# Adding eight experts' rows to a copy of the residual stream in DRAM by accumulating DMAs

## The edit

For the first eight experts (DG = 2 groups) the one-hot scatter is gone. SyncE now stores x1 to a second DRAM tensor, `sum_rows`, half a batch at a time. TensorE makes each of the eight experts' outputs with its tokens as the partitions (`row_out`, two products of 128x128 for an expert), VectorE weights them (`expert_rows`), and GpSimd adds the 128 rows of one expert to `sum_rows` by one indirect DMA with an add (`add_rows`). Each add waits for the one before to have landed. The adds stand between the last gathers and the splits in GpSimd's order. When all eight have landed, SyncE reads `sum_rows` back into `hs` by eight DMAs of 256 KB, and VectorE adds the scatter of the other eight experts to that. Group 3's transposes come two experts later than before.

```diff
-        NEXT_ROWS = (2, 1, 1, None)
+        NEXT_ROWS = (2, 1, 3, None)
...
+            def keep_x1(b, hf):
+                sp.dma_start(sum_by_chunk[b][:, hf * W:(hf + 1) * W],
+                             hs[:, b, hf * HALF:(hf + 1) * HALF, :].rearrange("p j d -> p (j d)")
+                             ).then_inc(x1_stored, 16)
...
+            sp.wait_ge(summed, 16 * DE)
+            for n in range(UNITS):
+                b, hf = n // 2, n % 2
+                sp.dma_start(hs[:, b, hf * HALF:(hf + 1) * HALF, :].rearrange("p j d -> p (j d)"),
+                             sum_by_chunk[b][:, hf * W:(hf + 1) * W]).then_inc(sum_read[n], 16)
...
-            for t in range(NG * B):
+            def gather(t):
...
+            def add_rows(e):
+                pool.wait_ge(row_value_ready, e + 1)
+                pool.wait_ge(x1_stored, 16 * UNITS)
+                if e > 0:
+                    pool.wait_ge(summed, 16 * e)
+                pool.indirect_dma_start(
+                    out=sum_rows, out_offset=bass.IndirectOffsetOnAxis(ap=sum_row[:, e:e + 1], axis=0),
+                    in_=row_value[:, e, :], in_offset=None, compute_op=ALU.add,
+                ).then_inc(summed, 16)
...
+            for t in range(9):
+                gather(t)
+            add_rows(0)
+            for t in (9, 10, 11):
+                gather(t)
+            add_rows(1)
+            for t in (12, 13):
+                gather(t)
+            add_rows(2)
+            for t in (14, 15):
+                gather(t)
+            add_rows(3)
+            add_rows(4)
+            remainder(2, 0)
+            remainder(2, 1)
+            add_rows(5)
+            add_rows(6)
+            remainder(3, 0)
+            remainder(3, 1)
+            add_rows(7)
...
+            def row_out(e):
+                s = e % SLOTS
+                pe.wait_ge(hidden_ready, e + 1)
+                pe.wait_ge(in_expert_out[s], 16)
+                if e >= G:
+                    pe.wait_ge(row_value_ready, e - G + 1)
+                for f in range(FH):
+                    ins = pe.matmul(row_out_bank[e % G][:, 0:D], hidden[(e // G) % 2][:, e % G, f, :],
+                                    experts[:, s, 2 * DFF + f * D:2 * DFF + (f + 1) * D],
+                                    start=(f == 0), stop=(f == FH - 1))
+                ins.then_inc(row_out_mm, 1)
...
-                if q == 1 and g >= 1:
+                if 0 <= e - 2 < DE:
+                    row_out(e - 2)
+                if q == 1 and g >= DG + 1:
                     expert_out(g - 1)
-                if q == G - 1 and g >= 2:
+                if q == G - 1 and g >= DG + 2:
                     for n in range(EARLY):
                         scatter(n, g - 2)
...
             for n in range(UNITS - 1):
                 b, hf = n // 2, n % 2
+                dve.wait_ge(sum_read[n], 16)
                 dve.wait_ge(scatter_mm, n + 1)
```

More of the change, by code:

```diff
@@ L62, in adaln_block @@
     PAD = (STEPS - 1) * S
+    DG = 2
+    DE = DG * G
     assert CH == P and D == P and M == 2 and STEPS * S == P and G * CAPACITY == P and W == 512
@@ L68, in adaln_block @@
     norm_rows = nc.dram_tensor("norm_rows", [B * L, D], F32, kind="Internal").ap()
+    sum_rows = nc.dram_tensor("sum_rows", [B * L, D], F32, kind="Internal").ap()
+    sum_by_chunk = sum_rows.rearrange("(b c j) d -> b c (j d)", b=B, j=STEPS)
     norm_by_chunk = norm_rows.rearrange("(b c j) d -> b c (j d)", b=B, j=STEPS)
@@ L101, in adaln_block @@
         half_start = sb("half_start", [P, 1])
+        batch_lane = sb("batch_lane", [P, 1], I32)
+        batch_start = sb("batch_start", [P, 1])
+        sum_row = sb("sum_row", [P, DE], U32)
+        row_weight = sb("row_weight", [P, DE])
         experts = sb("experts", [P, SLOTS, 2 * DFF + FH * D])
@@ L193, in adaln_block @@
         onehot, _ = over(conv, 0, BF16, NG, B, STEPS * CH)
+        row_value, at = over(conv, 0, F32, DE, D)
+        gate_rows, at = over(conv, at, F32, 1, D)
+        gate_rows = gate_rows[:, 0]
+        assert at <= DG * B * STEPS * CH * 2
         picked, at = over(gate_z, 0, F32, NG, B, D)
@@ L255, in adaln_block @@
         scatter_mm, final_ready = sem("scatter_mm"), sem("final_ready")
+        row_out_mm, row_value_ready = sem("row_out_mm"), sem("row_value_ready")
+        x1_stored, summed = sem("x1_stored"), sem("summed")
+        sum_read = [sem(f"sum_read{n}") for n in range(UNITS)]
         out_stored = sem("out_stored")
@@ L272, in adaln_block @@
         last_banks = (scatter_bank[UNITS - 1], scatter_bank[0])
+        row_out_bank = (bank[4], bank[5], bank[6], bank[7])
         FIRST_RSTD = [1, 2, 4, 5]
@@ L320, in load_expert_out @@
                 s = e % SLOTS
+                g = (e - SLOTS) // G
                 if e >= SLOTS and e % G == 0:
-                    sp.wait_ge(eout_mm, (e - SLOTS) // G + 1)
+                    if g < DG:
+                        sp.wait_ge(row_out_mm, G * (g + 1))
+                    else:
+                        sp.wait_ge(eout_mm, g - DG + 1)
                 sp.dma_start(experts[:, s, 2 * DFF:].rearrange("p (f d) -> p f d", f=FH), w3[e]).then_inc(
@@ L337, in _ @@
                     keep_norm(b, hf)
+                    sp.wait_ge(x1_ready, 2 * b + hf + 1)
+                    keep_x1(b, hf)
             sp.wait_ge(xhat3_ready, UNITS - 1)
@@ L341, in _ @@
             keep_norm(B - 1, 1)
+            sp.wait_ge(x1_ready, UNITS)
+            keep_x1(B - 1, 0)
+            keep_x1(B - 1, 1)
             for g in range(SLOTS // G, NG):
@@ L430, in _ @@
                       allow_small_or_imprecise_dtypes=True).then_inc(const_ready, 1)
+            pool.iota(batch_lane[:, :], pattern=[[0, 1]], base=0, channel_multiplier=1)
             pool.iota(lane[:, :], pattern=[[0, 1]], base=0, channel_multiplier=1).then_inc(const_ready, 1)
@@ L460, in _, with remainder @@
                 ).then_inc(picked_first[t] if t < B else picked_in[t // B], 16)
[L461 to L466, removed]
+            def add_rows(e):
[7 more added lines that the diff above has]
+                ).then_inc(summed, 16)
+            def remainder(g, i):
+                pool.wait_ge(hi_ready if i == 0 else mid_ready, g - DG + 1)
+                pool.tensor_tensor(rest, value if i == 0 else rest, parts[:, g, i], ALU.subtract
+                                   ).then_inc(rest_ready, 1)
+            for t in range(9):
[18 more added lines that the diff above has]
+            add_rows(7)
         @block.scalar
@@ L669, in part @@
                 if i == 0:
-                    act.wait_ge(value_ready, g + 1)
+                    act.wait_ge(value_ready, g - DG + 1)
                     act.activation(parts[:, g, 0], value, ACT.Copy).then_inc(hi_ready, 1)
                 elif i == 1:
-                    act.wait_ge(rest_ready, 2 * g + 1)
+                    act.wait_ge(rest_ready, 2 * (g - DG) + 1)
                     act.activation(parts[:, g, 1], rest, ACT.Copy).then_inc(mid_ready, 1)
                 else:
-                    act.wait_ge(rest_ready, 2 * g + 2)
+                    act.wait_ge(rest_ready, 2 * (g - DG) + 2)
                     act.activation(parts[:, g, 2], rest, ACT.Copy).then_inc(lo_ready, 1)
@@ L686, in _ @@
                                ).then_inc(silu_g_ready, 1)
-                if g >= 1 and q == G - 1:
+                if g >= DG + 1 and q == G - 1:
                     part(g - 1, 0)
-                if g >= 2 and q < 2:
+                if g >= DG + 2 and q < 2:
                     part(g - 2, q + 1)
@@ L943, in _ @@
                                     pick[:, q, 0:NG, :], start=True, stop=True)
+                for b in range(B):
+                    ins = pe.matmul(slot_bank[what][32 * b:32 * b + 32, NG * B:NG * B + DE], src[:, :],
+                                    ident[:, 32 * b:32 * b + DE], start=True, stop=True)
                 ins.then_inc(slots_mm, 1)
@@ L972, in expert_out @@
                     pe.wait_ge(in_expert_out[s], 16 * ((g * G + q) // SLOTS + 1))
-                if g >= 1:
-                    pe.wait_ge(value_ready, g)
+                pe.wait_ge(row_value_ready, DE)
+                if g > DG:
+                    pe.wait_ge(value_ready, g - DG)
                 for b in range(B):
@@ L989, in scatter @@
                 dest = dest or scatter_bank[n]
-                pe.wait_ge(onehot_ready, B * (g + 1))
-                pe.wait_ge(lo_ready, g + 1)
+                pe.wait_ge(onehot_ready, B * (g - DG + 1))
+                pe.wait_ge(lo_ready, g - DG + 1)
+                pe.wait_ge(row_value_ready, DE)
                 for k in tiles:
@@ L996, in scatter @@
                                         onehot[:, g, b, j * CH:(j + 1) * CH], parts[:, g, i, b, :],
-                                        start=(g == 0 and k == tiles[0] and i == 0),
+                                        start=(g == DG and k == tiles[0] and i == 0),
```

(40 more changed lines are left out.)

## The computation

```python
def _L0_ffn_ref(hidden_states, router_w1, router_w2, w1, w2, w3):
    ...
    expert_probs = jax.nn.softmax(router_logits.transpose(0, 2, 1), axis=-1)
    expert_weights, token_indices = jax.lax.top_k(expert_probs, cap)
    expert_weights = expert_weights / (expert_weights.sum(-1, keepdims=True) + 1e-09)
    expert_inputs = jax.vmap(lambda h, i: h[i])(hidden_states, token_indices)
    gate = jax.nn.silu(jnp.einsum('becd,edf->becf', expert_inputs, w1))
    value = jnp.einsum('becd,edf->becf', expert_inputs, w2)
    expert_out = jnp.einsum('becf,efd->becd', gate * value, w3)
    weighted = expert_out * expert_weights[..., None]
    ...
        return jnp.zeros((s, d), vals.dtype).at[idx.reshape(-1)].add(vals.reshape(-1, d))
...
h = _layernorm(x, axis=-1) * (1 + cb) + sb
x = x + gb * _L0_ffn_ref(h, ...)
```

## Where the time went without the edit

| what | value |
| --- | --- |
| time, median of 3 executions (lowest, highest) | 207.91 us (207.62, 207.95) |
| time of the profiled execution | 208.07 us |
| its span | 206.3 us |
| busy, TensorE / VectorE / ScalarE / GpSimd | 165.2 / 142.1 / 122.0 / 102.9 us |
| mean granted clock of TensorE | 0.892 |
| share of the chain that ended last: TensorE / ScalarE / GpSimd | 55% / 18% / 8% |

### Its profile

One profiled execution on the slowest core, in us unless ns is written; L12 is line 12 of the kernel. 1 busy time (PEld: TensorE's weight loads), 2 busy tenths in 40 slices (PEclk: granted clock), 3 DMA queues, 4 the chain that ended last, 5 costly groups with the idle time before them and its releaser, 6 DMA issues.

```text
span 206.3 us, 4088 instructions
## 1 busy us (share of the span) xinstructions
PE 165.2 (80%) x1430; PEld 119.6 (58%) x1430; DVE 142.1 (69%) x410; ACT 122.0 (59%) x278; POOL 102.9 (50%) x107
## 2 busy tenths in 40 slices
PE   0768499499599899879999997702687879999994
PEld 0543363245263586479978883101356779999994
DVE  2999819969979558976599985697766564132262
ACT  2277779989998985370569998430425446333100
POOL 4487986926922000294699993000777842433200
PEclk9995879759999999975799999985559999999999
DMA  5978700000000000000111121100116376000064
GB/s 142 394 190 272 245 2 0 0 3 0 0 0 0 3 2 2 0 5 0 51 51 54 51 102 56 51 0 0 38 46 200 101 202 215 25 3 5 0 252 158
DMA packets 12196, 15.05 MB, mean 73 GB/s; under 512 B 2192, under 2 KB 9104, under 8 KB 12176
## 3 DMA queue, kind: packets, MB, share of 16 engines
q1 hardware_dynamic: 11664, 13.75, 20.2%
q0 software_dynamic: 512, 1.05, 2.1%
HBM read 10.59 MB, written 4.19 MB: 72 GB/s over the span
## 4 chain that ended last, share of the span: by engine, by line
PE 55%; ACT 18%; POOL 8%; DVE 7%; issue 5%; DMA 4%; SPq 1%; POOLq 0%; DVEq 0%; ACTq 0%
PE bank L995 10%; PE bank L915 9%; POOL gate_z L457 8%; PE bank L805 6%; ACT xn L475 6%; PE bank L901 4%; ACT xhat L475 3%; PE bank L1014 3%; PE bank L980 3%; PE bank L887 3%; ACT conv L573 3%; PE bank L710 2%; DMA gate_z<-norm_rows,slot_row 2%; DMA y<-in_w_mod 2%; PE bank L833 2%
## 5 line engine op out<-in xcount | busy, mean ns | idle before, releaser
L1091 DVE SCALAR_TENSOR_TENSOR conv<-u,vec,conv 128x1024 f32<-128x1024 f32 x24 | 37.9, 1589 | 8.1 <-ACT conv L573 7.6
L376 POOL TENSOR_TENSOR rstd<-var,minus_half 128x8 f32<-128x8 f32 (+1 forms) x16 | 21.8, 1359 | 19.4 <-DVE var L1076 12.5
L457 POOL DMA_INDIRECT gate_z<-norm_rows,slot_row x16 | 17.0, 1065 | 22.4 <-DVE slot_row L1281 17.8
L995 PE MATMUL bank<-gate_z,conv 128*128 128x128 bf16 x384 | 21.9, 219 | 0.0
L995 PEld LDWEIGHTS bank<-gate_z,conv 128*128 128x128 bf16 x384 | 21.6, 98 | 0.2 <-issue 0.2
L915 PE MATMUL bank<-wout_g,y 128*128 128x128 f32 x128 | 19.8, 318 | 0.5 <-DVE y L1207 0.5
L805 PE MATMUL bank<-xn_t,win_t 128*128 128x512 f32 x32 | 19.1, 712 | 1.0 <-ACT xn_t L500 1.0
L915 PEld LDWEIGHTS bank<-wout_g,y 128*128 128x128 f32 x128 | 18.2, 226 | 2.1 <-DVE y L1207 0.8
L475 ACT ACTIVATE xhat<-hs,neg_shift,rstd 128x128 f32<-128x128 f32 x28 | 11.5, 484 | 10.7 <-POOL neg_shift L378 10.7
L1014 PE MATMUL bank<-gate_z,experts 128*128 128x128 f32 x128 | 17.0, 290 | 0.8 <-issue 0.8
L1014 PEld LDWEIGHTS bank<-gate_z,experts 128*128 128x128 f32 x128 | 15.9, 203 | 1.9 <-issue 1.9
(11 more groups left out here) (196 smaller groups left out, 354.9 us busy)
## 6 DMA issues: line engine op xcount, KB each, us to landing
experts<-in_w SPq DMA_DIRECT2D x48, 128.0 KB, 2.9
norm_rows<-xhat SPq DMA_DIRECT2D x8, 256.0 KB, 2.0
out<-hs SPq DMA_DIRECT2D x7, 256.0 KB, 2.5
xs<-in_x SPq DMA_DIRECT2D x3, 512.0 KB, 5.8
xs<-in_x SPq DMA_DIRECT2D x2, 256.0 KB, 3.7
y<-in_w_mod SPq DMA_DIRECT2D x1, 384.0 KB, 4.4
win_t<-in_w_in_t SPq DMA_DIRECT2D x1, 256.0 KB, 6.0
gate_z<-norm_rows,slot_row POOLq DMA_INDIRECT x16, 2.7
```

The source lines that it names most:

```text
L376: ins = pool.tensor_tensor(r, var[:, kind, b, j0:j0 + n], minus_half[:, 0:n], ALU.pow)
L457: pool.indirect_dma_start(out=picked[:, t // B, t % B, :], out_offset=None, in_=norm_rows, in_offset=bass.IndirectOffsetOnAxis(ap=slot_row ...
L995: ins = pe.matmul(dest[:, k * D:(k + 1) * D], onehot[:, g, b, j * CH:(j + 1) * CH], parts[:, g, i, b, :], start=(g == 0 and k == tiles[0] ...
L1091: dve.scalar_tensor_tensor(out=acc, in0=u[:, m, HALO - s:HALO - s + STEPS, :], scalar=conv_w[:, CONV_TAPS * (m + 1) - 1 - s:CONV_TAPS * (m ...
```

## Measured

Slower: a run takes 5.5% more time than it did.

| | before | after |
| --- | --- | --- |
| time, median | 207.8 us | 220.81 us (218.52 to 223.41) |
| time of the profiled execution | 208.07 us | 219.5 us |
| its span | 206.3 us | 217.6 us |
| ratio to before, 95% interval | | 1.055 (1.049 to 1.061) |
| busy, TensorE / GpSimd | 165.2 / 102.9 us | 154.4 / 109.8 us |

The ratio leaves out the two longest of the four executions after (222.13 and 223.41 us, each over 1.5% above the shortest), so it is smaller than the ratio of the medians.

What follows compares the result with a forecast made beforehand. The bound was the serial chain of adds, then read-back and stores: last landing at 195.5 us, about 2 us to the first read, 12.7 for 4.2 MB, 2.3 closing store, span 212.5; plus 1.8 gives about 214 us, range 209 to 222.

Steps and rivals of the forecast that it cites:

- a serial chain of adds on GpSimd: On GpSimd, in place of 192 scatter products: eight adds of 3.0 us make 24 us, the first three overlapping with gathers.
- TensorE's saving: Scatter on TensorE: 192 of 384 products go, 10.8 us; TensorE, done near 201 us, waits for nobody and sets nothing.
- The price of one add: Each add on GpSimd: at least a gather's 0.30 us of issue and 2.7 us to landing, so 3.0 us.
- The splits' end: Group 3's splits: end only slightly before the earlier 192.97 us, as removed TensorE work makes up for the late start.
- the late group 3: Group 3's start: three adds before gather 15 delay it at least 3.7 us, to about 173.5 us instead of 169.88.
- the eighth add: Behind the last remainder on GpSimd: issued at about 192 us, landing at about 195.5 us.
- The tail: After the last add lands: about 2 us to the first read, 12.7 us for 4.2 MB, 2.3 us of closing store.
- the closing store: At the kernel's end: 2.3 us (206.3 - 203.99), added after the 12.7 us for reads and stores.
- The sum: Whole kernel: span ends at 212.5 us; 1.8 us between span and time gives about 214 us.

## Looking back

### Why the prediction was right, and which of its terms were too small

The prediction was 214 us, 209 to 222, slower; measured were 220.81 us, ratio 1.055 (1.049 to 1.061) to 207.8 us. The mechanism was the one that it named: a serial chain of adds on GpSimd, and only behind the last of them 2.1 MB read back and 2.1 MB stored.

**The main cause.** The eight accumulating DMAs cost about 16.7 us, and the rest of the change gains about 5. With the adds left out, and everything else kept (the copy, its stores, the reads), the kernel took 202.51 us, in one execution, against 207.78 us before. With the adds kept and only the read-back left out it took 211.51 us, a ratio of 1.020. In ratios, 1.055 - 1.020 gives about 7 us that the reads cost because they are last; 1.020 - 0.975 (202.51/207.78) gives about 9.5 us by which the adds delay group 3's gathers and splits, and with them TensorE. The adds wait for each other's landing, and they share GpSimd's queue, which runs in order, with the gathers and the splits, so each add is late or makes a split late. Moving them in that order gains little: all gathers first took 218.88 us (ratio 1.057), all adds ahead of the splits 217.18 us (1.045).

**TensorE's saving is real and off the path: right, but TensorE does wait.** The prediction let 10.8 us of scatter vanish without effect, with TensorE done near 201 us and waiting for nobody. Its busy time fell by 10.8 us, from 165.2 to 154.4; that both figures are the same is chance, because the scatter alone fell by 9.1 us (21.9 to 12.8), part of it at a lower clock, and other products came and went with the change. The profile after shows it idle for 2.11 and 2.88 us before its scatters, and its last products, which wait for VectorE's sums, end at 206.17 us.

**The price of one add: a term that was mis-sized.** It was put at 3.0 us, the gather's 0.30 us of issue and 2.7 us to landing, as a lower bound, and then used as the price. Two adds back to back, at 188.61 and 192.65 us, stand 4.04 us apart, and two others, at 174.30 and 179.62 us, 5.32 us. GpSimd is busy 1.6 us with one, against 0.98 us with a plain indirect write, and the last landed after 4.54 us. With plain writes in place of the adds, landing in 2.25 us, the kernel took 215.26 us. That is close to the 214 predicted, but not because the chain then ran as predicted: the eighth write landed at 198.22 us, where the prediction had 195.5. The Trainium skill, page "DMA: Bandwidth & Descriptors", section "Anatomy of one DMA — SWDGE (gpsimd) path", gives a fixed cost of about 2.0 us plus the bytes over 436e3 per us; for 64 KB that is an estimate of 2.15 us. The plain write agrees with it at 2.25 us to landing; the accumulating one does not, with 3.26 and 4.54 us.

**The splits' end: wrong by 5 us, the largest error.** The prediction let them end slightly before 192.97 us, because less TensorE work would make up for the late group 3. They ended at 197.96. Group 3 started at 176.19 us, not 173.5: each of the three adds ahead of its last gather held GpSimd's queue for 1.9 us instead of 1.24, and the first of them waited 3.88 us for its rows, a wait that the prediction had left out. The shorter work did make up some time: from group 3's transposes to the last split's end it took 23.1 us before and 18.7 us without the adds. But 3.0 of these 4.4 us were lost again, a second thing that the prediction had left out: group 3's split, whose input was ready at 191.01 us (the profile has ScalarE's first part from 190.38 for 0.63 us), sat on GpSimd behind an add that was itself waiting for the one before, and ran only at 194.21 us. So the eighth add was issued at 197.45 us and landed at 201.98, where 192 and 195.5 were predicted: about 5.5 of the 6.5 us are the late issue, and 1.0 is the longer landing.

**The tail: right in sum.** From the last landing to the end of the span 17.0 us were predicted (2.0 until the first read lands, 12.7 for 4.2 MB at 330 GB/s, 2.3 for the closing store); it took 217.6 - 201.98 = 15.6 us. VectorE had the first read 2.6 us after its issue. All the rest, the closing store included, took 13.0 us, about what the 4.2 MB were to take, so the 2.3 us added for that store were too much.

**The sum.** A landing 6.5 us too late and a tail 1.4 us shorter than predicted give a span of 217.6 us instead of 212.5, and for this profiled execution 219.5 us instead of 214. The two errors have opposite signs, so the total came out somewhat nearer than its terms.

**The waits between the adds are not the loss by themselves.** With a DRAM tensor for each add, and so without those waits, the kernel took 218.87 us (ratio 1.058), because the last add was still behind the last split. With the waits kept and all adds ahead of the splits, GpSimd waited 13.3 us for five landings, and the last add was issued at 193.81 us. Either hold is enough to keep the last add late. With one shared tensor the waits should stay, as two experts can pick the same token: the Trainium skill, page "DMA: Bandwidth & Descriptors", section "Rules for kernel authors", says that an accumulating DMA reads its destination and writes it later, so that another write in between is lost, and that one waits for the earlier one's semaphore. No run here tried what happens to shared rows without the waits.

**What stays open.** No run has the adds both without waits and ahead of the splits. Without waits two adds stood 1.9 us apart, and the fifth went out at 175.58 us; so the eighth could go out near 181 us and land, 4.4 us later, near 186, when the first split's input is ready. That is an estimate from the run with a DRAM tensor for each add; by it the reads would lie under the splits and the scatter, and nothing would wait for them. But the separate tensors would then have to be summed, which no run has priced. How much TensorE's lower clock costs was read from single executions only: 2.9 us of expert products in the kernel without the read-back, and 1.6 us in the changed kernel's first 72 scatters, as shown below.

### What to carry to other kernels

When work moves from a busy engine to DMAs, ask what can run while they land: here the sums had to come back through DRAM, and the read-back and the stores, 4.2 MB, were put in series behind the last of them. Before adding DMAs to an engine's queue, read what else that queue serves in order; a split of 1.16 us that stands behind an add waits for the add before it, and a gather behind an add waits for that add's rows. Where two holds keep the same instruction late, taking one away shows little, so do not drop the other from the list. And price a new kind of DMA above its nearest relative in the trace, not at it.

### What the runs showed of the hardware

An indirect DMA with an add is dearer than its plain form in three ways: 1.6 against 0.98 us of GpSimd, 3.26 to 4.54 against 2.25 us to landing, and more packets. The software queue's line on the page of the changed kernel has 1664 packets, 1.57 MB and 4.4% of 16 engines with its eight adds. With plain writes in their place the line is:

```profile
q0 software_dynamic: 768, 1.57, 2.5%
```

and with neither:

```profile
q0 software_dynamic: 512, 1.05, 1.8%
```

Adds and writes have the same bytes counted, but an add makes (1664 - 512)/8 = 144 packets where a write makes (768 - 512)/8 = 32.

TensorE's granted clock fell in some stretches behind waits, and not in others. Two stretches of the changed kernel (us, then busy us and instructions of PE, PEld, DVE, ACT, POOL, then PEclk, DMA share, GB/s):

```profile
185.00:190.00 5.00, 2.58 (x75) 2.35 (x76) 1.03 (x4) 1.57 (x3) 3.71 (x3) 0.98 0.01 3
190.00:195.00 5.00, 5.00 (x64) 5.00 (x62) 0.34 (x2) 0.63 (x1) 2.53 (x3) 0.67 0.20 15
```

After a stretch in which it was busy for 2.58 of 5 us, TensorE was granted 0.67 on average, that is partly the lower of its two levels, while it was fully busy: the 72 scatters there took 5.81 us. Without the adds the same 72 took 4.18 us at a granted clock of 1.00, although there too TensorE had waited 2.20 us just before and had been busy for only 1.95 of the 5 us from 180 to 185. So what it did before does not settle here when the clock falls. In the kernel before, where TensorE was busy all through from 170 to 200 us, the clock stayed at 1.00.
